# Layer 2 of a graph network: output rows of all nodes summed on TensorE, copied and stored by ScalarE

### Which function is being tuned?

```python
def _gat_layer(x, src, dst, n_nodes, W, a_src, a_dst, b):
    h = x @ W
    alpha_s = h @ a_src
    alpha_d = h @ a_dst
    e = jax.nn.leaky_relu(alpha_s[src] + alpha_d[dst], NEG_SLOPE)
    m = jax.ops.segment_max(e, dst, num_segments=n_nodes)
    w = jnp.exp(e - m[dst])
    z = jax.ops.segment_sum(w, dst, num_segments=n_nodes)
    alpha = w / (z[dst] + 1e-16)
    out = jax.ops.segment_sum(alpha[:, None] * h[src], dst, num_segments=n_nodes)
    return out + b

x = x + _L0_gnn_ref(relu(layernorm(x)), ...)          # edge sums and a network
h = relu(layernorm(x))
x = x + _gat_layer(relu(_gat_layer(h, ..., W1, ...)), ..., W2, a_src2, a_dst2, b2)
```

### Which lines change?

TensorE sums each block in a PSUM bank (`ps_n`): an identity product with `lin`, one with `dx`, and a product of a row of ones with the bias row. ScalarE copies the bank to the output buffer and stores it. `out_rows` is gone from VectorE. The blocks are divided 14, 14, 12 and 9 ahead of ScalarE's exponentials of parts 0 to 3, in place of 12, 12, 12 and 13 ahead of VectorE's parts.

```diff
@@ -1133,6 +1133,7 @@
         lin = tmp.sb("lin", [P, NB, J, ROW])
         dx = dh[:, 0:NB]
         oout = tmp.sb("oout", [P, NO, J, D])
+        one_row = tmp.sb("one_row", [1, P])
         gT = tmp.sb("gT", [P, 2, CH // 2])
         hT = tmp.sb("hT", [P, 2, CH // 2])
         ps_n = [tmp.ps(f"ps_n{k}", [P, 4, P]) for k in range(2)]
@@ -1159,6 +1160,7 @@
         joined, join_pe, join_act, pair_ready, ends_spread, pair_zero = (sem(n) for n in (
             "joined", "join_pe", "join_act", "pair_ready", "ends_spread", "pair_zero"))
         result = [sem(f"result{k}") for k in range(2)]
+        one_set = sem("one_set")
         ctx.enter_context(nc.allow_non_contiguous_dma(reason="one half of each node's row"))
         block = tmp.block()
 
@@ -1197,8 +1199,8 @@
         merged_view = W["merged_rows"].rearrange("(p c) f -> p c f", p=P)
         own_view = W["own_rows"].rearrange("(p c) f -> p c f", p=P)
         edge_units = sum(len(e) for e in edges)
-        share2 = CHUNKS // (NP - 1)
-        later = [list(range(k * share2, CHUNKS if k == NP - 2 else (k + 1) * share2)) for k in range(NP - 1)] + [[]]
+        ends2 = (0, 14, 28, 40, CHUNKS, CHUNKS)
+        later = [list(range(ends2[k], ends2[k + 1])) for k in range(NP)]
 
         @block.sync
         def _(sp):
@@ -1265,6 +1267,7 @@
         @block.gpsimd
         def _(pool):
             nc.gpsimd.memset(pair[:], 0.0).then_inc(pair_zero, 1)
+            nc.gpsimd.memset(one_row[:], 1.0).then_inc(one_set, 1)
             nc.gpsimd.indirect_dma_start(
                 out=own[:], out_offset=None, in_=W["tab1"],
                 in_offset=bass.IndirectOffsetOnAxis(ap=con["dstg"][:, 0:1], axis=0)).then_inc(lead_own_in, 16)
@@ -1381,6 +1384,17 @@
                 stage(("lead", 0))
             pe.wait_ge(ends_spread, 1)
             nc.tensor.matmul(ps_m[:, 3 * P:3 * P + 1], con["joins"][:], sm[:, 20:21], start=True, stop=True).then_inc(join_pe, 1)
+            pe.wait_ge(one_set, 1)
+            for i in range(CHUNKS):
+                b = i % NB
+                pe.wait_ge(lin_in[b], 16 * (i // NB + 1))
+                pe.wait_ge(rest_in[b], 16 * (i // NB + 1))
+                wait(pe, out_added, i - 1)
+                bank = ps_n[i % 2][:].rearrange("p a n -> p (a n)")
+                nc.tensor.matmul(bank, con["ident"][:], lin[:, b, :, 0:D], start=True, stop=False)
+                nc.tensor.matmul(bank, con["ident"][:], dx[:, b], start=False, stop=False)
+                nc.tensor.matmul(bank, one_row[:], con["gb2row"][0:1].unsqueeze(1).to_broadcast([1, J, D]),
+                                 start=False, stop=True).then_inc(rest_added, 1)
             second = joins(1)
             next(second)
             next(second)
@@ -1446,6 +1460,10 @@
                 stage(("lead", 0))
             for k in range(NP):
                 for i in later[k]:
+                    act.wait_ge(rest_added, i + 1)
+                    wait(act, out_saved[i % NO], 16 * (i // NO))
+                    nc.scalar.copy(oout[:, i % NO].rearrange("p j c -> p (j c)"),
+                                   ps_n[i % 2][:].rearrange("p a n -> p (a n)")).then_inc(out_added, 1)
                     act.wait_ge(out_added, i + 1)
                     parts, view = node_view(W["out"], i, D)
                     act.dma_start(view, oout[0:parts, i % NO]).then_inc(out_saved[i % NO], 16)
@@ -1551,18 +1569,6 @@
                     link(nc.vector.tensor_tensor(S[:, cols, 0:D], F[:, cols, 0:D], S[:, cols, HALF:HALF + D], ALU.add))
                     nc.vector.tensor_tensor(S[:, cols, 0:D], S[:, cols, 0:D],
                                             gb2.unsqueeze(1).to_broadcast([P, w, D]), ALU.add).then_inc(result[0], 1)
-
-            def out_rows(nodes):
-
-                for i in nodes:
-                    b, o = i % NB, i % NO
-                    dve.wait_ge(lin_in[b], 16 * (i // NB + 1))
-                    dve.wait_ge(rest_in[b], 16 * (i // NB + 1))
-                    wait(dve, out_saved[o], 16 * (i // NO))
-                    nc.vector.tensor_tensor(oout[:, o], lin[:, b, :, 0:D], dx[:, b], ALU.add).then_inc(rest_added, 1)
-                    dve.wait_ge(rest_added, i + 1)
-                    nc.vector.tensor_tensor(oout[:, o], oout[:, o], gb2.unsqueeze(1).to_broadcast([P, J, D]),
-                                            ALU.add).then_inc(out_added, 1)
 
             def leads(layer):
 
@@ -1625,7 +1631,6 @@
             link(nc.vector.tensor_tensor_scan(ade[:, ::-1], con["going"][:, ::-1], adend[:, ::-1], sm[:, 21:22],
                                               ALU.mult, ALU.add))
             for k in range(NP):
-                out_rows(later[k])
                 part(1, k)
             leads(1)
```

### Where does the old version spend its time?

The page is one execution under the profiler, slowest core; times in us unless marked ns, Lnnn a source line. Parts: engine busy times, 40 slices in busy tenths (PEclk is TensorE's granted clock), DMA queues, the critical chain, the costliest instruction groups (busy, mean ns, idle before and its releaser), DMA issues. The chain is left out here.

```text
span 1853.3 us, 22333 instructions
## 1 busy us (share of the span) xinstructions
PE 754.4 (41%) x5773; PEld 482.6 (26%) x5773; DVE 1035.5 (56%) x2611; ACT 612.9 (33%) x1780; POOL 1105.6 (60%) x1019
## 2 busy tenths in 40 slices
PE   0044555544278888888544556663000000000000
PEld 0033444434234444443233445552000000000000
DVE  0265676676666666666323898983187794910000
ACT  0044555555356666666333344441000000000000
POOL 1047888888617776323257777502777772577776
PEclk9976665677599999999867778896555555555555
DMA  3796777677458998665277789979527637210000
GB/s 93 301 338 126 154 156 144 148 160 151 102 178 272 278 273 257 215 212 175 98 195 207 209 114 221 204 99 171 158 60 198 174 82 250 85 33 18 17 18 15
DMA packets 302149, 294.57 MB, mean 159 GB/s; under 512 B 186586, under 2 KB 227876, under 8 KB 300412
## 3 DMA queue, kind: packets, MB, share of 16 engines
q1 hardware_dynamic: 207394, 151.78, 31.6%
q10 hardware_dynamic: 41242, 104.35, 16.0%
q0 software_dynamic: 53440, 37.62, 14.2%
HBM read 143.98 MB, written 151.82 MB: 160 GB/s over the span
## 5 line engine op out<-in xcount | busy, mean ns | idle before, releaser
L846 POOL DMA_INDIRECT agg_tables<-tot_agg,idx_agg x196 | 316.7, 1616 | 160.6 <-DVE idx_agg L663 88.3
L1041 POOL DMA_INDIRECT ring_mlp<-node_table,dtile_dense x196 | 198.3, 1012 | 234.0 <-issue 186.9
L1303 POOL DMA_INDIRECT out_dram<-S_layers,rowidx_all x196 | 192.3, 981 | 107.6 <-issue 62.1
L1292 POOL DMA_INDIRECT F_layers<-node_table,idx_layers x196 | 200.2, 1021 | 85.2 <-issue 59.4
L1274 POOL DMA_INDIRECT F_layers<-node_table,src_all x196 | 185.0, 944 | 59.7 <-issue 59.7
L1066 PE MATMUL ps_h_mlp<-hxT_mlp,w_dense 128*128 128x512 f32 x392 | 192.0, 613 | 3.9 <-ACT hid_mlp L935 3.9
L761 PE MATMUL ps_n_agg<-lo_agg,hi_agg 128*128 128x392 bf16 x196 | 66.1, 486 | 221.2 <-DVE lo_agg L706 215.3
L1358 PE MATMUL ps_m_layers<-ident_all,m_layers 128*128 128x128 f32 x4 | 1.2, 388 | 331.8 <-DVE m_layers L1507 331.8
L935 ACT ACTIVATE hid_mlp<-ps_h_mlp,hbias_dense 128x512 f32<-128x512 f32 x196 | 124.8, 682 | 33.8 <-PE ps_h_mlp L1066 28.6
L821 ACT ACTIVATE square_agg<-xs_agg,negmean_dense 128x64 f32<-128x64 f32 x392 | 130.6, 337 | 0.0
L1423 ACT ACTIVATE sc_layers<-sc_layers 128x96 f32<-128x96 f32 (+2 forms) x10 | 2.7, 269 | 371.1 <-DVE sc_layers L1512 371.1
(11 more groups left out here) (267 smaller groups left out, 1883.7 us busy)
## 6 DMA issues: line engine op xcount, KB each, us to landing
agg_tables<-zero_early ACTq DMA_DIRECT2D x48, 544.0 KB, 6.5
node_table<-zero_early SPq DMA_DIRECT2D x48, 528.0 KB
node_table<-row_mlp ACTq DMA_DIRECT2D x48, 528.0 KB, 5.4
ag_mlp<-agg_tables ACTq DMA_DIRECT2D x48, 512.0 KB, 4.4
dh_layers<-node_table SPq DMA_DIRECT2D x96, 256.0 KB, 4.8
own_rows<-ring_mlp SPq DMA_DIRECT2D x49, 264.0 KB, 5.4
node_table<-lin_layers SPq DMA_DIRECT2D x48, 264.0 KB
lin_layers<-node_table SPq DMA_DIRECT2D x48, 264.0 KB, 3.6
```

Source lines behind the costliest of these rows:

```text
L846: nc.gpsimd.indirect_dma_start(out=W["sums"], out_offset=bass.IndirectOffsetOnAxis(ap=idx[:, b, i:i + 1], axis=0), in_=tot[:, b, i], in_of ...
L1041: nc.gpsimd.indirect_dma_start(out=ring[:, slot, i, :], out_offset=None, in_=W["tab1"], in_offset=bass.IndirectOffsetOnAxis(ap=con["dtile" ...
L1292: nc.gpsimd.indirect_dma_start(out=F[:, c, :], out_offset=None, in_=W["tab2"], in_offset=bass.IndirectOffsetOnAxis(ap=idx2[:, c:c + 1], ax ...
L1303: nc.gpsimd.indirect_dma_start(out=W["out"], out_offset=bass.IndirectOffsetOnAxis(ap=con["rowidx"][:, c:c + 1], axis=0), in_=S[:, c, 0:D], ...
```

### What were the times without the change?

| | |
|---|---|
| median of 3 runs | 1851.92 us (1851.89 to 1854.61) |
| profiled execution | 1855.13 us, span 1853.3 us |
| busy in the span | TensorE 754.4 us, VectorE 1035.5, ScalarE 612.9, GpSimd 1105.6 |
| 1379 to 1453 us | TensorE 0.00 us, VectorE 57.33, ScalarE 0.57, GpSimd 57.24; granted clock 0.50 |
| 1527 to 1588 us | TensorE 0.00 us, VectorE 36.59, ScalarE 0.51, GpSimd 12.16; granted clock 0.50 |
| 1588 to 1660 us | TensorE 0.80 us, VectorE 40.59, ScalarE 0.78, GpSimd 55.25; granted clock 0.50 |

### Faster or slower?

The kernel now needs 2.9% less time.

The changed kernel took 1799.8 us (median of 4 runs, 1794.55 to 1801.92) against 1853.06 us of the kernel before in the same runs: 53.3 us less, a ratio of 0.9708 with an interval from 0.9684 to 0.9732.

The account below looks back on a forecast made before the run. The second layer's end was taken as bound by GpSimd, idle 45.5 us for the last block's store before scattering. Removing only that wait gave 1851.9 - 45.5 = 1806.4 us; predicted 1807 us, range 1801 to 1820 us.

Parts of the forecast that it names:

- it idles 45.5 us for the last store: GpSimd between last gather (1540.6 us) and first scatter (1587.4 us): 45.5 us idle, ended by the last block's store, goes.
- the gathers were taken to last as long as before: GpSimd's second-layer gathers: taken at 1.32 us per column, last starting at 1540.6 us, with no saving in the sum.
- The sum had one term, -45.5 us: Whole kernel: only GpSimd's wait goes, scatters stay as long; 1851.9 - 45.5 = 1806.4 us.
- VectorE loses 1.4 us a block: VectorE in the second layer: sheds 1.4 us of work per block, without gain, as its work has slack behind the scatters.
- 3.4 us a block once warm: TensorE's output blocks: three 128x512 products, 2.04 us just after idling, 1.12 us once busy, give 3.4 us a block.
- the last store near 1511 us: End of the last 9 blocks: 1475 + 31 + 5 for the last store = 1511 us.
- 1475 + 31: Last 9 blocks on TensorE and ScalarE: start near 1475 us and take 31 us before the last store.
- taken as 5 us: Store of the last output block: 5 us allowed after the blocks are made.
- 30 us were forecast: Margin on GpSimd: the last store lands near 1511 us, 30 us ahead of the last gather.
- The rival way: TensorE stays slow, groups and parts delay each other; last store near 1595 us, time about 1860 us; chance of slower 0.02.

### Why the prediction found the main cause and put the gain 8 us too low

**What ended the time, and why it fell.** GpSimd gathers 196 columns, must see all 49 blocks of output rows stored, and then scatters 196 columns to the end. The prediction said that it idles 45.5 us for the last store, and that this idle goes as the last store moves ahead of the last gather. It did: the idle is 0.3 us, and from the first scatter to the end the kernel takes 265.9 us, against 265.8 us before. This is the main cause, 45.2 us of the 53.3 us. Two runs show it from both sides. With VectorE still making all blocks, but ahead of its part 0, the kernel took 1795.5 us where the kernel before took 1846.0 us. With TensorE and ScalarE making them, but the last nine behind the exponentials of part 3, the wait was back with 32.5 us and the time at 1822.7 us, where the kernel before took 1848.2 us and the changed kernel, by its ratio, 1794.2 us. So most of the gain is a matter of when the blocks are made; who makes them is worth the smaller term that follows.

**The step that failed: the gathers were taken to last as long as before.** The sum had one term, -45.5 us. The stretch from the first to the last gather also fell, from 258.3 us (257.6 in a second trace) to 250.4 us. The prediction said that VectorE loses 1.4 us a block, and that this has slack behind the scatters; it overlooked that VectorE's add of two SBUF tiles holds up GpSimd, which is on the path. Before, 24 gathers took over 1.05 us, and each began while VectorE was in an add with both inputs in SBUF, 21 in the block adds and 3 in the large add at the end of a part; over the usual 0.94 us they lost 14.8 us together. After, only 3 are left, with 7.0 us, beside the large adds. The difference is 7.8 us; 0.4 us of it is the last gather's own length, behind the stretch, and 7.5 us are nearly all of the stretch's 7.9 us. With 49 such adds put back into the changed kernel, 23 more gathers were delayed and the stretch was 255.6 us; with one input of each add in PSUM none was, and it was 250.1 us.

The timelines of the changed kernel show one of the three delays that are left, at the large add of a part:

```profile
1371.01 3.36 DVE L1569 TENSOR_TENSOR S_layers<-F_layers,S_layers 128x3072 f32<-128x3072 f32 x1
1374.40 3.35 DVE L1570 TENSOR_TENSOR S_layers<-S_layers,ps_v_layers 128x3072 f32<-128x3072 f32 x1
```

```profile
1371.31 3.88 POOL L1295 DMA_INDIRECT F_layers<-node_table,idx_layers  x1 [0.31 <-issue]
1375.49 0.94 POOL L1295 DMA_INDIRECT F_layers<-node_table,idx_layers  x1 [0.30 <-issue]
```

The gather that meets L1569 (two SBUF inputs) takes 3.88 us; the one beside L1570 (one input in PSUM) takes 0.94 us, though both adds take 3.4 us. The Trainium skill, page "SBUF — State Buffer", section "Who interferes with whom", says that a VectorE instruction with two SBUF inputs contends with a GpSimd instruction that reads SBUF, since its second input comes through the read interface that they share. The trace agrees: 3.88 against 0.94 us, for gathers that take their row numbers from an SBUF tile (`idx_layers`).

**The sum with both terms.** 45.2 + 7.9 = 53.1 us, beside a measured 53.3 us between the medians. The profiled runs differ by 3.4 us more, by an earlier first gather; the lag ahead of it was 2.5 to 9.6 us over eight traces, and 9.6 and 4.8 us with the same code. That the sum meets the medians to 0.2 us is partly luck, since the four runs of the changed kernel alone spread over 7 us.

**TensorE's pace.** Forecast were 3.4 us a block once warm, and the last store near 1511 us. It was 2.97 us a block. The last copy began at 1506.3 us, as the forecast has it (1475 + 31), but by two misses that cancel: the group began at 1468.9 us and went faster, and then the last block stood 10.4 us until its load was there. Its store was taken as 5 us and needed 12 us, to 1518.9 us. That left 10 us ahead of the last gather's start where 30 us were forecast, which was enough.

Both delays could be read from the trace of the kernel before: there too the last block waited 6.3 us for its load, and its store needed 15.0 us. With VectorE making all blocks first, the load needed 15.7 us with no save near it, but the store only 6.2 us. So the saves, of 1584 KB each, slow the store and not the load. What sets the load apart is its shape: the last block has 106 partitions in place of 128. In the packet records the store of a whole block is 128 packets of 2,048 bytes and 16 of 4 bytes, that of the last block 106 and 2. If each of the small ones closes the work of one DMA engine, only 2 of 16 engines carry the last block; this is inferred, and no run varies it. The rival way, that TensorE stays slow and the groups delay one another past 1587 us, did not come about: after each pause only the first two to five products were slow (the granted clock was 0.58 from 1279 to 1284 us and 1.00 from 1284 to 1328 us).

**The division 14, 14, 12, 9** is not the cause: with 12, 12, 12, 13 as before, the kernel took 1791.0 us where the kernel before took 1846.0 us, ratio 0.9713 against 0.9708, with a wait of 2.1 us left.

### What carries over to other kernels?

- When one engine must wait for a side job before its last long stretch, look at the time when the job's last piece lands, and at what stands ahead of that piece in its engine's order; here one line that moved the side job forward brought 50.5 us (ratio 0.973, from 0.9714 to 0.9747), and moving it to idle engines 53.3 us (0.9708, from 0.9684 to 0.9732), so that the times alone don't tell the two apart.
- An engine with slack can still slow the engine on the path: for each instruction beside GpSimd's gathers, look at where its inputs lie. Compare the longest gathers with what VectorE was doing at their start; the mean (979 against 1021 ns) hides it.
- Before trusting a margin, price the last transfer by its own row in the trace, not by the median of its kind: stores have a median of 4.2 us, but the last took 12 to 15 us beside large saves. A last block that is cut short can be the slowest: its load needed 15 to 16 us, where the loads of whole blocks have medians of 3.6 and 4.9 us.

### What did the runs show of the hardware that was not expected?

- An add of 3.36 us with two SBUF inputs made the gather that began 0.30 us into it take 3.88 us in place of 0.94 us; the gather ended 0.8 us after the add. The add itself was not slowed (3.36 against 3.35 us for the next, with one input in PSUM).
- Twelve such adds of 0.69 us in a row, with only 0.03 us between them, did not shut GpSimd out for 8.7 us: each gather took 1.15 us and the next began 1.45 us after it, 0.2 us more than the usual 1.25 us. Many short adds cost far less than one long one: 23 delayed gathers lost some 5 us, three large adds 7 us.
- A product of the one-partition bias row takes as long as one of 128 partitions: 1.12 us against 1.02 to 1.13 us, so that adding a bias on TensorE costs about a third of the block.
- Scatters are held up in the same way: with all blocks made first, a scatter that began 0.65 us into a 3.36 us add with two SBUF inputs took 3.56 us in place of 0.97 us.
